# The end of a last pass over adjacency blocks, reordered so that the first half of the output tiles is complete before the second half of the last five tiles is summed

## The chip, the cores and the metric

The kernel runs on one core of a Trainium2 chip (trn2). The metric is the device time of one execution in microseconds; the median of three runs is given. Times inside an execution are counted from the start of its span, the stretch from its first to its last instruction.

## The reference

The reference is a graph network of four blocks over 3,125 nodes with 256 features and 50,000 edges. Each block normalizes the rows, applies a rectifier, and adds the result of one graph layer to x. The last two are:

```python
h = jnp.maximum(_layernorm(x, axis=-1), 0.0)
x = x + relu(segment_sum(edge_weight[:, None] * (h @ W2)[src], dst))      # _L2_gnn_ref
h = jnp.maximum(_layernorm(x, axis=-1), 0.0)
feat_n = h * norm_out[:, None]
rst = concatenate([segment_sum(feat_n[src], dst), segment_sum(edge_attr, dst)], 1) @ W3
x = x + relu(rst * norm_in[:, None] + bias3)                              # _L3_gnn_ref
return x
```

norm_out and norm_in are the inverse square roots of the out- and in-degree, at least 1. The lines are condensed from the two layer functions and their calls.

## The kernel before

The nodes are padded to 25 tiles of 128 rows (T = 25) and ranked by in-degree. A segment sum is done in one of two ways. A **gather pass** fetches, in 416 rounds, one row of 1 KB for each of 128 nodes with an indirect DMA of POOL (L799) into one of the slots of the buffer G, and VectorE folds each round into the accumulator acc (L1794), with its edge weight in the third layer. A **dense pass** multiplies by the adjacency matrix, which the kernel builds itself and keeps in DRAM in two column halves: adj_ranked0 for the output tiles 0 to 12, adj_ranked1 for the output tiles 13 to 24 (HALVES, HALF_T = 13). A block is the part of one source tile in one half: 128 x 1664 or 128 x 1536 bf16 values, 426 or 393 KB.

The fourth layer's segment sum is dense, and it is done beside the third layer's gather. The gather finishes the tiles from the last (24) to the first. The q-th finished tile is tile_at(q) = 24 - q. For each q, VectorE makes the new x and its moments (`moments`, L2185 to L2189), then the scales (`scales`, L2195 to L2197); ScalarE normalizes (L1172); TensorE transposes it (L1547) and multiplies it by the weights (L1551); and the product is split into three bf16 parts whose sum has fp32's precision. ScalarE copies part one (L1182), VectorE subtracts it (`first_rest`, L2204), ScalarE copies part two (L1165), and VectorE subtracts again for part three (`third_part`, L2209). The semaphore part3 counts tiles that have all three.

The dense pass takes the source tiles in seven GROUPS of positions q: 0-3, 4-7, 8-11, 12-15, 16-19, 20-22 and 23-24. One group in one half is a **group pass** (`group(j, hb)` of TensorE, L1537). For every output tile of the half it does three matmuls (one for each part) for each source tile of the group, 128x128 by 128x256. Two output tiles share one PSUM bank. VectorE adds the finished sums of a pass, scaled by norm_in, to the second half of H (`group_sums`, L2217) and counts `made`, which TensorE waits on before it writes the bank again. The semaphore `sums` counts the output tiles that TensorE has summed, over all passes.

The order is written by hand. TensorE runs group j's first half after tile g[-1] + 1 and its second half after tile g[-1] + 3, at the end after tile 24: so the last passes are group 4's second half, (tile q = 23), group 5's first half, (tile q = 24), group 5's second half, group 6's first half, group 6's second half. VectorE's order around the end of the gather is: fold the rounds of turn 25, first part; third_part(22); sums of group 4's second half; the last eight folds; moments(24), first_rest(23), scales(24), third_part(23); sums of group 5's first half; first_rest(24), third_part(24); sums of group 5's second half; `spilled_rows` (nothing but two marks where no node exceeds its cap); sums of group 6. In the last passes `last_tile` (L2250) follows each tile's sum: out = max(H, 0) + x, and increments `out`.

The blocks of a pass are loaded by SP (L658) into `last_block[0..3]`, four buffers inside wreg behind the weights. The load of group j in a half waits for every output tile of the pass before:

```python
w(sp, L["ro"]["sums"], j * T + a)
sp.wait_ge(ranked[b], 16 * uses[b])
sp.dma_start(last_block[b][:, 0:(z - a) * P], adj_ranked[hb][t * P:(t + 1) * P, :])
```

POOL's queue after the gather holds only `scatter("ro", out, ...)` (L731): 25 indirect DMAs, tile 0 first, each after its `out` count, each writing 128 rows of 1 KB to the output.

Of the kernel before, what the change touches and what calls it, by code (L numbers as in the profile page):

```python
# [8 lines left out]
BF16 = mybir.dt.bfloat16  # L9
# [4 lines left out]
P = 128  # L14
# [3 lines left out]
def build_gnn(nc, x_in, src_in, dst_in, attr_in, type_in, weight_in,  # L18
# [54 lines left out]
    with ExitStack() as ctx:  # L73
# [246 lines left out]
        def tile_at(p):  # L320

            return T - 1 - p
# [11 lines left out]
        def group_of(p):  # L334

            return next(j for j, g in enumerate(GROUPS) if p in g)
        last_block = [wreg[:, KH * HID + b * HW // 2:KH * HID + (b + 1) * HW // 2].bitcast(BF16) for b in range(NB)]
        assert UPPER + RING * 3 * D // 2 <= 9600 and KH * HID + NB * HW // 2 <= 3 * KH * HID

        def dense_out(t):  # L340

            j = t - HALVES[1][0] if t >= HALVES[1][0] else t
            return banks[j // 2][:, (j % 2) * D:(j % 2 + 1) * D]
# [91 lines left out]
        def w(eng, s, v):  # L435

            if not isinstance(v, int) or v > 0:
                eng.wait_ge(s, v)
# [90 lines left out]
        def _(sp):  # L529
# [119 lines left out]
                    adj_blocks(4)  # L649
            sp.wait_ge(ea["sum"], T)  # L650
            uses = [len(range(b, len(PASS) * BLOCKS, NB)) + LATER[b] for b in range(NB)]
            for j, group in enumerate(GROUPS):
                for hb, (a, z) in enumerate(HALVES):
                    for b, q in enumerate(group):
                        t = tile_at(q)
                        w(sp, L["ro"]["sums"], j * T + a)
                        sp.wait_ge(ranked[b], 16 * uses[b])
                        sp.dma_start(last_block[b][:, 0:(z - a) * P], adj_ranked[hb][t * P:(t + 1) * P, :])\  # L658
                            .then_inc(ranked[b], 16)
                        uses[b] += 1  # L660


        @block.gpsimd
# [523 lines left out]
        def _(pe):  # L1187
# [337 lines left out]
            def group(j, hb):  # L1525

                a, z = HALVES[hb]
                pe.wait_ge(S["part3"], GROUPS[j][-1] + 1)
                for b in range(len(GROUPS[j])):
                    uses[b] += 1  # L1530
                    pe.wait_ge(ranked[b], 16 * uses[b])
                for t in range(a, z):
                    if (t - a) % 2 == 0:
                        w(pe, S["made"], j * T + min(t - a + 2, HALF_T) if hb else (j - 1) * T + min(HALF_T + t + 2, T))
                    for b, q in enumerate(GROUPS[j]):
                        for m in range(3):
                            mm = pe.matmul(dense_out(t), last_block[b][:, (t - a) * P:(t - a + 1) * P], last_part(q, m),  # L1537
                                           start=b == 0 and m == 0 and (t - a) % 2 == 0, stop=b == len(GROUPS[j]) - 1 and m == 2,
                                           skip_group_check=True)
                    mm.then_inc(S["sums"], 1)  # L1540

            for q in range(T):
                t = tile_at(q)
                pe.wait_ge(S["rows"], q + 1)
                w(pe, S["rest"], q)
                for k in range(KD):
                    mm = pe.transpose(ps_m[:, k * P:(k + 1) * P], H[:, t, k * P:(k + 1) * P], ident[:, :])  # L1547
                mm.then_inc(S["turned"], 1)
                pe.wait_ge(S["lhs"], q + 1)
                for k in range(KD):  # L1550
                    mm = pe.matmul(ps_m[:, D:2 * D], tile_T[:, q % 2, k * P:(k + 1) * P], wl3[:, k, :], start=k == 0, stop=k == KD - 1)  # L1551
                mm.then_inc(S["mm"], 1)
                for j, g in enumerate(GROUPS[:-1]):
                    if q == g[-1] + 1:
                        group(j, 0)
                    if q == min(g[-1] + 3, T - 1):
                        group(j, 1)
            group(len(GROUPS) - 1, 0)
            group(len(GROUPS) - 1, 1)


        @block.vector
        def _(ve):
# [647 lines left out]
            def group_sums(j, hb, each=None):  # L2211

                a, z = HALVES[hb]
                w(ve, S6["made"], j * T + a)
                for t in range(a, z):
                    ve.wait_ge(S6["sums"], j * T + min(a + (t - a) // 2 * 2 + 2, z))
                    ve.scalar_tensor_tensor(out=H[:, t, D:2 * D], in0=dense_out(t), scalar=norm_in[:, t:t + 1],  # L2217
                                            in1=H[:, t, D:2 * D], op0=ALU.mult, op1=ALU.add).then_inc(S6["made"], 1)
                    if each and t > a:
                        each(t - 1)  # L2220
                if each:
                    each(z - 1)

            def beside_gather(i, h):

                if (i, h) == (0, 1):
                    attribute_rows(range(0, 16))
                if (i, h) == (1, 0):
                    attribute_rows(range(16, T))
                if h:  # L2230
                    if 0 <= i - 3:
                        third_part(i - 3)
                    if 1 <= i <= T - 1:
                        moments(i - 1)
                else:
                    if 0 <= i - 2:
                        scales(i - 2)
                    if 0 <= i - 3:
                        first_rest(i - 3)
                for j, group in enumerate(GROUPS):  # L2240
                    if (i, h) == (group[-1] + 5, 0):
                        group_sums(j, 0)
                    if (i, h) == (group[-1] + 6, 1):
                        group_sums(j, 1)
            rounds(5, D, "weighted", turns=RI, hook=beside_gather)

            def last_tile(t):

                ve.wait_ge(S6["made"], (len(GROUPS) - 1) * T + t + 1)
                ve.scalar_tensor_tensor(out=acc256[:, t, :], in0=H[:, t, D:2 * D], scalar=0.0, in1=x[:, t, :],  # L2250
                                        op0=ALU.max, op1=ALU.add).then_inc(S6["out"], 1)
            moments(T - 1)
            first_rest(T - 2)
            scales(T - 1)
            third_part(T - 2)
            group_sums(len(GROUPS) - 2, 0)
            first_rest(T - 1)
            third_part(T - 1)
            group_sums(len(GROUPS) - 2, 1)
            spilled_rows(6, D, "scaled", H[:, :, D:2 * D])  # L2260
            for hb in range(2):
                group_sums(len(GROUPS) - 1, hb, last_tile)


# [24 lines left out]
```

## Time and profile before

| what | value |
|---|---|
| three runs, median | 2727.65 us |
| three runs, lowest and highest | 2726.73 and 2732.61 us |
| profiled execution, own time | 2731.91 us |
| profiled execution, span | 2729.9 us |
| granted TensorE clock, mean | 0.838 |
| PE / DVE / POOL busy | 74% / 59% / 55% of the span |
| ACT busy | 20% of the span |

The profiled execution is one more execution, 4.26 us above the median of the three. Its own time holds 2.0 us that lie outside the span. PE is TensorE's matmuls, DVE is VectorE, ACT is ScalarE, and SPq is the DMA issuing of SyncE. The busy shares are means over a kernel of many stages; the change touches only the last one, some 100 us long, so it has to be read in that stretch.

### The profile page before, as it was taken

Reading aid. Unit: us, or ns where it says so; the run is one execution under the profiler, and the core shown is the slowest. Engines: PE = TensorE matmul, PEld = TensorE weight load, DVE = VectorE, ACT = ScalarE, POOL = GpSimd, SP = SyncE. Lnnn points to the kernel's source line nnn. Section 1 sums busy time; section 2 is a strip of 40 time slices with the busy share of each in tenths; the row PEclk is TensorE's granted clock in tenths of the full one; section 3 lists DMA queues with packets and bytes.
Section 4 is the critical chain, followed back from the end, with each engine's and each line's share of the span. In section 5 each row is a group of like instructions: output and inputs, shape, how many; then the busy total and the mean of one; then the engine's idle time right before and its main releaser. Section 6 shows DMA issues by size and latency. Waiting matters only on the chain.

```text
span 2729.9 us, 32404 instructions
## 1 busy us (share of the span) xinstructions
PE 2012.1 (74%) x10914; PEld 1294.1 (47%) x10968; DVE 1607.7 (59%) x2953; ACT 549.2 (20%) x1121; POOL 1508.4 (55%) x1487
## 2 busy tenths in 40 slices
PE   4999355546743988997999999888999315654565
PEld 3555243434313877543444444336887214543454
DVE  8793666653356878025687888754023555565663
ACT  1344133322124433321111111020012000100100
POOL 0145777777774432237677777700012777777753
PEclk9999555558876999998999999999999557877777
DMA  4335566674436987137777887813333334444452
GB/s 135 123 141 177 169 168 162 166 185 150 144 108 201 320 289 270 58 122 226 232 248 248 246 255 249 238 48 132 100 103 98 102 105 151 147 129 151 128 124 88
DMA packets 244436, 452.89 MB, mean 166 GB/s; under 512 B 117900, under 2 KB 148116, under 8 KB 237489
## 3 DMA queue, kind: packets, MB, share of 16 engines
q0 software_dynamic: 88016, 283.11, 34.8%
q1 hardware_dynamic: 62494, 109.50, 11.9%
q10 hardware_dynamic: 93764, 58.28, 7.1%
q8 instruction: 83, 1.36, 0.2%
q14 instruction: 79, 0.65, 0.1%
HBM read 357.41 MB, written 93.43 MB: 165 GB/s over the span
## 4 chain that ended last, share of the span: by engine, by line
PE 18%; POOL 12%; DMA 10%; DVE 8%; issue 7%; DVEq 1%; ACT 0%; SPq 0%; POOLq 0%; ACTq 0%
POOL G L799 12%; DMA G<-table_hp,idx 5%; PE ps_o L1458 5%; PE ps_o L1410 4%; DMA G<-table,idx 4%; DVE acc L1800 3%; PE ps_T L1458 2%; DVE acc L1794 2%; PE ps_o L1366 2%; DVE H L2217 1%; PE ps_T L1537 1%; PE ps_o L1537 1%; PE ps_T L1393 1%; DMA wreg<-adj_ranked 1%; DVE acc L1835 1%
## 5 line engine op out<-in xcount | busy, mean ns | idle before, releaser
L799 POOL DMA_INDIRECT G<-table,idx x832 | 844.9, 1015 | 259.0 <-issue 208.7
L1800 DVE TENSOR_TENSOR acc<-acc,G 128x256 f32 (+1 forms) x832 | 465.4, 559 | 345.6 <-DMA G<-table,idx 172.9
L799 POOL DMA_INDIRECT G<-table_hp,idx x416 | 430.0, 1034 | 141.7 <-issue 87.4
L1410 PE MATMUL ps_o<-x,wreg 128*128 128x512 bf16 x1832 | 408.1, 381 | 9.9 <-DVE x L2075 4.0
L1794 DVE SCALAR_TENSOR_TENSOR acc<-G,wt,acc 128x256 f32 x416 | 201.6, 485 | 215.0 <-DMA G<-table,idx 148.5
L1410 PEld LDWEIGHTS ps_o<-x,wreg 128*128 128x128 bf16 x1875 | 184.1, 98 | 239.0 <-issue 20.1
L1458 PE MATMUL ps_o<-acc,G 128*128 128x256 bf16 x1700 | 264.4, 273 | 0.0
L731 POOL DMA_INDIRECT table<-H,node_of x25 | 24.0, 962 | 315.0 <-ACT H L1138 314.7
L1547 PE MATMUL ps_m<-ident,H 128*128 128x128 f32 x50 | 14.0, 373 | 225.2 <-ACT H L1172 225.2
L1273 PE MATMUL ps_o<-wreg 128*128 128x100 bf16 x588 | 117.7, 370 | 82.5 <-DVE wreg L1911 82.5
L1220 PE MATMUL ps_o<-wreg,tile_T 128*128 128x512 f32 x400 | 177.9, 595 | 0.0
L1458 PEld LDWEIGHTS ps_o<-acc,G 128*128 128x128 bf16 x1700 | 167.0, 98 | 20.0
L1458 PE MATMUL ps_o<-H,G 128*128 128x256 bf16 x850 | 149.8, 275 | 0.0
L1537 PE MATMUL ps_o<-acc,wreg 128*128 128x256 bf16 x1275 | 141.5, 273 | 0.0
L2058 DVE TENSOR_TENSOR H<-ps_o,H 128x512 f32<-128x512 f32 x181 | 123.7, 683 | 30.0 <-PE ps_o L1410 28.3
L1458 PE MATMUL ps_T<-acc,G 128*128 128x256 bf16 x800 | 131.2, 277 | 12.4 <-issue 12.4
L1458 PE MATMUL ps_T<-H,G 128*128 128x256 bf16 x400 | 77.3, 281 | 84.0 <-DMA G<-adj,node_of 75.2
L1273 PEld LDWEIGHTS ps_o<-wreg 128*128 128x128 bf16 x588 | 86.1, 148 | 108.8 <-DVE wreg L1911 85.7
L1537 PEld LDWEIGHTS ps_o<-acc,wreg 128*128 128x128 bf16 x1275 | 124.8, 98 | 14.5
L1911 DVE TENSOR_TENSOR wreg<-acc,tile_T 128x2048 bf16<-128x2048 bf16 x104 | 109.4, 1104 | 28.2 <-PE ps_o L1273 20.8
L1537 PE MATMUL ps_T<-acc,wreg 128*128 128x256 bf16 x600 | 92.6, 331 | 44.4 <-DVE acc L2209 18.4
L745 POOL DMA_INDIRECT G<-adj,node_of x50 | 53.6, 1072 | 128.3 <-PE ps_o L1458 54.8
(303 smaller groups left out, 2964.4 us busy)
## 6 DMA issues: line engine op xcount, KB each, us to landing
table<-G ACTq DMA_DIRECT2D x25, 1024.0 KB, 4.0
wreg<-adj_ranked SPq DMA_DIRECT2D x63, 384.0 KB, 4.6
G<-table,idx POOLq DMA_INDIRECT x832, 2.8
adj<-wreg ACTq DMA_DIRECT2D x13, 800.0 KB, 5.4
adj_ranked<-G SPq DMA_DIRECT2D x25, 416.0 KB, 6.9
G<-adj_ranked SPq DMA_DIRECT2D x25, 416.0 KB, 3.2
wreg<-adj_ranked SPq DMA_DIRECT2D x25, 416.0 KB, 5.3
adj<-acc ACTq DMA_DIRECT2D x12, 800.0 KB, 5.9
```

The lines of the kernel that those rows point to most:

```text
L745: po.indirect_dma_start(out=adj_in[k % NB][:, 0:(z - a) * P], out_offset=None, in_=adj[hb][:, :], in_offset=bass.IndirectOffsetOnAxis(ap=n ...
L799: po.indirect_dma_start(out=gathered(width, h, u), out_offset=None, in_=table, in_offset=bass.IndirectOffsetOnAxis(ap=idx[:, kind, r:r + 1 ...
L1220: mm = pe.matmul(ps_o[c][:, :], tile_T[:, s, k * P:(k + 1) * P], w0[:, k, c * HID:(c + 1) * HID], start=k == 0, stop=k == KD - 1)
L1273: mm = pe.matmul(banks[bank % 7][:, 0:16 * T].rearrange("p (h c) -> p h c", c=16)[:, :, 4 * n:4 * n + 4], lo_one[b][:, :, 4 * g + n], hi_o ...
L1366: mm = pe.matmul(bank[:, :], H[:, tile_at(q), k * P:(k + 1) * P], w_y[:, k, :], start=False, stop=last and k == KH - 1)
L1410: mm = pe.matmul(sum_bank(j, t)[:, :], piece_of(m, n, z - a)[:, b, (t - a) * P:(t - a + 1) * P], set_part(SETS[j][n - 1 - b], k), start=b ...
L1458: mm = pe.matmul(dense_out(t), adj_in[k % NB][:, (t - a) * P:(t - a + 1) * P], part(n, m, of), start=s == 0 and m == 0 and (t - a) % 2 == ...
L1537: mm = pe.matmul(dense_out(t), last_block[b][:, (t - a) * P:(t - a + 1) * P], last_part(q, m), start=b == 0 and m == 0 and (t - a) % 2 == ...
L1794: return ve.scalar_tensor_tensor(out=view[:, t, :], in0=row, scalar=weight, in1=view[:, t, :], op0=ALU.mult, op1=ALU.add)
L1800: return ve.tensor_tensor(view[:, t, :], view[:, t, :], row, ALU.max if kind == "max" else ALU.add)
L1911: ve.tensor_tensor(made, of[:, window, some].unsqueeze(1).to_broadcast([P, columns, 16]), iota_rep[:, 0:columns, :], ALU.is_equal).then_in ...
L2058: ins = ve.tensor_tensor(H[:, t, :], bank[:, :], H[:, t, :], ALU.add)
```

## The change

TensorE's and VectorE's work of the last two groups is put in another order, and SP's loads with it.

- Group 5's first half (tiles q = 20 to 22) stays where it is.
- Then comes one pass over the first half with the two tiles q = 23 and 24 (`end(0, ...)`): the output tiles 0 to 12 are complete after it.
- Then comes one pass over the second half with all five tiles q = 20 to 24 (`end(1, ...)`), where there were two passes, of three tiles and of two.
- SP loads, when group 4 is done, four first-half blocks (q = 20 to 23) into last_block[0..3]; when the gather's last fold is done, the first-half block of q = 24 and the second-half blocks of q = 20 to 22 into the gather's buffer G (end_block[0..3]); and when group 5's first half is summed, the second-half blocks of q = 23 and 24 into last_block[0..1].
- VectorE takes first_rest(24) and third_part(24) inside the sums of group 5's first half, behind its output tiles 5 and 7; spilled_rows comes right behind these sums.

```diff
+        end_block = [G[:, :, :].rearrange("p b f -> p (b f)").bitcast(BF16)[:, b * HW:(b + 1) * HW] for b in range(4)]
+        SUMS5 = (len(GROUPS) - 2) * T
...
-            for j, group in enumerate(GROUPS):
+            for j, group in enumerate(GROUPS[:-2]):
...
+            sp.wait_ge(L["ro"]["sums"], SUMS5)
+            for b in range(4):
+                sp.wait_ge(ranked[b], 16 * uses[b])
+                block_to(last_block[b], ranked[b], T - 5 + b, 0)
+                uses[b] += 1
+
+            sp.wait_ge(acc_done, 3 * PER_PASS)
+            sp.wait_ge(kept, 32)
+            block_to(end_block[3], kept, T - 1, 0)
+            for b in range(3):
+                sp.wait_ge(ranked[b], 16 * uses[b])
+                block_to(end_block[b], ranked[b], T - 5 + b, 1)
+
+            sp.wait_ge(L["ro"]["sums"], SUMS5 + HALF_T)
+            sp.wait_ge(ranked[3], 16 * uses[3])
+            block_to(last_block[0], ranked[3], T - 2, 1)
+            sp.wait_ge(kept, 48)
+            block_to(last_block[1], kept, T - 1, 1)
...
-                    if q == min(g[-1] + 3, T - 1):
+                    if q == g[-1] + 3 and j < len(GROUPS) - 2:
                         group(j, 1)
-            group(len(GROUPS) - 1, 0)
-            group(len(GROUPS) - 1, 1)
+
+            def end(hb, made, sources):
+
+                a, z = HALVES[hb]
+                for t in range(a, z):
+                    if (t - a) % 2 == 0:
+                        pe.wait_ge(S["made"], made + min(t - a + 2, HALF_T))
+                    for b, (q, block) in enumerate(sources):
+                        for m in range(3):
+                            mm = pe.matmul(dense_out(t), block[:, (t - a) * P:(t - a + 1) * P], last_part(q, m),
+                                           start=b == 0 and m == 0 and (t - a) % 2 == 0, stop=b == len(sources) - 1 and m == 2,
+                                           skip_group_check=True)
+                    mm.then_inc(S["sums"], 1)
+            pe.wait_ge(S["part3"], T)
+            pe.wait_ge(ranked[3], 16 * (uses[3] + 1))
+            pe.wait_ge(kept, 48)
+            end(0, SUMS5, [(T - 2, last_block[3]), (T - 1, end_block[3])])
+            for b in range(3):
+                pe.wait_ge(ranked[b], 16 * (uses[b] + 1))
+            pe.wait_ge(ranked[3], 16 * (uses[3] + 2))
+            pe.wait_ge(kept, 64)
+            end(1, SUMS5 + HALF_T, [(T - 5 + b, end_block[b]) for b in range(3)] + [(T - 2, last_block[0]), (T - 1, last_block[1])])
...
-            group_sums(len(GROUPS) - 2, 0)
-            first_rest(T - 1)
-            third_part(T - 1)
-            group_sums(len(GROUPS) - 2, 1)
+
+            def last_parts(t):
+                if t == 4:
+                    first_rest(T - 1)
+                if t == 6:
+                    third_part(T - 1)
+            group_sums(len(GROUPS) - 2, 0, last_parts)
+            ve.wait_ge(S6["made"], SUMS5 + HALF_T)
             spilled_rows(6, D, "scaled", H[:, :, D:2 * D])
-            for hb in range(2):
-                group_sums(len(GROUPS) - 1, hb, last_tile)
+            group_sums(len(GROUPS) - 1, 0, last_tile, SUMS5 + HALF_T)
+            group_sums(len(GROUPS) - 1, 1, last_tile, SUMS5 + 2 * HALF_T)
```

`block_to(to, s, q, hb)` is the load that stood in SP's loop, as a function. `group_sums` takes the count of `made` and `sums` from which it starts as an argument.

## Rows read from the trace of the kernel before

**Rows 1.** The page's header and its chain, shares of the span

```profile
span 2729.9 us, 32404 instructions
PE 18%; POOL 12%; DMA 10%; DVE 8%; issue 7%; DVEq 1%; ACT 0%; SPq 0%; POOLq 0%; ACTq 0%
```

**Rows 2.** The chain from 2625 us on: start us, us, what

```profile
2634.82 7.95 DMA G<-table,idx
...
2661.30 4.30 DMA wreg<-adj_ranked
```

**Rows 3.** POOL's timeline, output issues (first two, two later, last): start us, busy us

```profile
2689.76 1.08 POOL L731 DMA_INDIRECT out_dram<-acc,node_of  x1 [43.85 <-DVE acc L2250]
2691.15 1.13 POOL L731 DMA_INDIRECT out_dram<-acc,node_of  x1 [0.31 <-issue]
...
2698.70 0.98 POOL L731 DMA_INDIRECT out_dram<-acc,node_of  x1 [0.30 <-issue]
2699.99 0.99 POOL L731 DMA_INDIRECT out_dram<-acc,node_of  x1 [0.30 <-issue]
...
2723.07 0.98 POOL L731 DMA_INDIRECT out_dram<-acc,node_of  x1 [0.30 <-issue]
```

**Rows 4.** TensorE's timeline from 2644 us: start us, busy us, [idle before, releaser]

```profile
2644.78 6.77 PE L1537 MATMUL ps_T<-acc,wreg 128*128 128x256 bf16 x36 [12.61 <-DVE H L2217]
2651.38 9.01 PE L1537 MATMUL ps_o<-acc,wreg 128*128 128x256 bf16 x81
2660.22 0.38 PE L1547 MATMUL ps_m<-ident,H 128*128 128x128 f32 x2
...
2665.85 6.48 PE L1537 MATMUL ps_T<-acc,wreg 128*128 128x256 bf16 x36 [3.64 <-DMA wreg<-adj_ranked]
2672.16 8.02 PE L1537 MATMUL ps_o<-acc,wreg 128*128 128x256 bf16 x72
2684.87 4.21 PE L1537 MATMUL ps_T<-acc,wreg 128*128 128x256 bf16 x24 [4.69 <-DMA wreg<-adj_ranked]
2688.92 6.06 PE L1537 MATMUL ps_o<-acc,wreg 128*128 128x256 bf16 x54
```

**Rows 5.** VectorE's timeline from 2654 us, and one row of ScalarE's

```profile
2654.23 0.48 DVE L1794 SCALAR_TENSOR_TENSOR acc<-G,wt,acc 128x256 f32 x1 [0.21 <-DVE acc L1794]
...
2657.83 0.43 DVE L2209 TENSOR_TENSOR acc<-acc 128x256 bf16<-128x256 f32 x1 [0.97 <-ACT acc L1165]
2658.18 1.65 DVE L2217 SCALAR_TENSOR_TENSOR H<-ps_T,norm_in,H 128x256 f32<-128x256 f32 x4
...
2663.27 0.41 DVE L2204 TENSOR_TENSOR acc<-ps_m,acc 128x256 f32<-128x256 f32 x1
2663.71 0.42 ACT L1165 ACTIVATE acc<-acc 128x256 bf16<-128x256 f32 x1 [0.75 <-DVE acc L2204]
2664.16 0.43 DVE L2209 TENSOR_TENSOR acc<-acc 128x256 bf16<-128x256 f32 x1 [0.48 <-ACT acc L1165]
...
2687.70 0.88 DVE L2217 SCALAR_TENSOR_TENSOR H<-ps_T,norm_in,H 128x256 f32<-128x256 f32 x2 [6.59 <-PE ps_T L1537]
2688.49 0.41 DVE L2250 SCALAR_TENSOR_TENSOR acc<-H,x 128x256 f32<-128x256 f32 x1
```

**Rows 6.** Windows: after ACT come POOL busy, granted TensorE clock, DMA share, GB/s

```profile
2630.00:2640.00 10.00, 1.70 (x10) 0.99 (x7) 2.37 (x5) 1.04 (x3) 7.56 (x9) 0.83 0.86 210
2660.00:2665.00 5.00, 1.74 (x10) 1.03 (x7) 4.11 (x11) 1.46 (x4) 0.00 (x0) 0.89 0.66 232
2665.00:2670.00 5.00, 4.15 (x20) 2.93 (x21) 0.05 (x1) 0.00 (x0) 0.00 (x0) 0.50 0.01 4
2681.00:2685.00 4.00, 0.13 (x1) 0.13 (x2) 0.11 (x3) 0.00 (x0) 0.00 (x0) 0.93 0.67 213
```

**Rows 7.** SP's block loads between 2655 and 2670 us, the three of group 5's second half

```profile
L658 SPq DMA_DIRECT2D wreg<-adj_ranked x3: 319/382/382, 2660.4 to 2661.3; - x3
DMA to landing us min/median/max: 3.1/3.6/4.3
```

More of the change, by code:

```diff
@@ L337, in build_gnn @@
         last_block = [wreg[:, KH * HID + b * HW // 2:KH * HID + (b + 1) * HW // 2].bitcast(BF16) for b in range(NB)]
+        end_block = [G[:, :, :].rearrange("p b f -> p (b f)").bitcast(BF16)[:, b * HW:(b + 1) * HW] for b in range(4)]
+        SUMS5 = (len(GROUPS) - 2) * T
+        assert GROUPS[-2] == range(T - 5, T - 2) and GROUPS[-1] == range(T - 2, T)
         assert UPPER + RING * 3 * D // 2 <= 9600 and KH * HID + NB * HW // 2 <= 3 * KH * HID
@@ L651, in _, with block_to @@
             uses = [len(range(b, len(PASS) * BLOCKS, NB)) + LATER[b] for b in range(NB)]
-            for j, group in enumerate(GROUPS):
+            def block_to(to, s, q, hb):
+                a, z = HALVES[hb]
+                t = tile_at(q)
+                sp.dma_start(to[:, 0:(z - a) * P], adj_ranked[hb][t * P:(t + 1) * P, :]).then_inc(s, 16)
+            for j, group in enumerate(GROUPS[:-2]):
                 for hb, (a, z) in enumerate(HALVES):
                     for b, q in enumerate(group):
-                        t = tile_at(q)
                         w(sp, L["ro"]["sums"], j * T + a)
                         sp.wait_ge(ranked[b], 16 * uses[b])
-                        sp.dma_start(last_block[b][:, 0:(z - a) * P], adj_ranked[hb][t * P:(t + 1) * P, :])\
-                            .then_inc(ranked[b], 16)
+                        block_to(last_block[b], ranked[b], q, hb)
                         uses[b] += 1
+            sp.wait_ge(L["ro"]["sums"], SUMS5)
[14 more added lines that the diff above has]
+            block_to(last_block[1], kept, T - 1, 1)
         @block.gpsimd
@@ L1555, in _ @@
                         group(j, 0)
-                    if q == min(g[-1] + 3, T - 1):
+                    if q == g[-1] + 3 and j < len(GROUPS) - 2:
                         group(j, 1)
-            group(len(GROUPS) - 1, 0)
-            group(len(GROUPS) - 1, 1)
+            def end(hb, made, sources):
+                a, z = HALVES[hb]
+                for t in range(a, z):
[16 more added lines that the diff above has]
+            end(1, SUMS5 + HALF_T, [(T - 5 + b, end_block[b]) for b in range(3)] + [(T - 2, last_block[0]), (T - 1, last_block[1])])
         @block.vector
@@ L2209, in third_part, with group_sums @@
                 ve.tensor_tensor(last_part(q, 2), last_rest(q), last_part(q, 1), ALU.subtract).then_inc(S6["part3"], 1)
-            def group_sums(j, hb, each=None):
+            def group_sums(j, hb, each=None, before=None):
                 a, z = HALVES[hb]
-                w(ve, S6["made"], j * T + a)
+                if before is None:
+                    before = j * T + a
+                w(ve, S6["made"], before)
                 for t in range(a, z):
-                    ve.wait_ge(S6["sums"], j * T + min(a + (t - a) // 2 * 2 + 2, z))
+                    ve.wait_ge(S6["sums"], before + min((t - a) // 2 * 2 + 2, z - a))
                     ve.scalar_tensor_tensor(out=H[:, t, D:2 * D], in0=dense_out(t), scalar=norm_in[:, t:t + 1],
@@ L2242, in beside_gather @@
                         group_sums(j, 0)
-                    if (i, h) == (group[-1] + 6, 1):
+                    if (i, h) == (group[-1] + 6, 1) and j < len(GROUPS) - 2:
                         group_sums(j, 1)
@@ L2247, in last_tile @@
             def last_tile(t):
-                ve.wait_ge(S6["made"], (len(GROUPS) - 1) * T + t + 1)
+                ve.wait_ge(S6["made"], SUMS5 + HALF_T + t + 1)
                 ve.scalar_tensor_tensor(out=acc256[:, t, :], in0=H[:, t, D:2 * D], scalar=0.0, in1=x[:, t, :],
```

## The prediction

> **What bounds the kernel now.** I read the page's header and chain first, then the chain, the timelines and windows of the last 100 us, since the diff reaches nothing earlier. The gather of the last pass is paced by POOL and the DMA engines and ends with the fold at 2654.23 [rows 5]. Behind it stands an end of 75 us [rows 1, 2], in three parts. Until 2665.85 TensorE sums the first half of group 5 (13 tiles x 9 = 117 matmuls, 36 + 81 in the rows) and works the last tile's products [rows 4]. From there come three passes of 108, 78 and 72 matmuls, each started by a block load that is issued only when the pass before has freed its buffers: 4.30 us of the first such load stands in the chain [rows 2]. And from 2689.76 POOL issues the 25 output rows [rows 3].
>
> The reader is to see this in rows 3: there is no wait between the first and the last output issue. 24 intervals take 2723.07 - 2689.76 = 33.31 us, 1.39 us each, and every one is preceded only by its 0.30 us of issue. The span ends 2729.9 - 2723.07 = 6.8 us after the last issue. So once the first output row is ready, the kernel needs 33.3 + 6.8 = 40.1 us, and what TensorE does in that time is hidden as long as no row comes late. The gain or loss of this change is therefore the shift of one moment, the first output issue, provided POOL is not starved later.
>
> **What the change does, step by step.** The matmuls stay 258: before 12 x 9 + 13 x 6 + 12 x 6, after 13 x 6 + 12 x 15. Twelve evictions of VectorE at 0.41 us go (4.9 us) [rows 5], off the deciding path, since POOL is slower than VectorE there. What moves is the order: the first 13 tiles need only group 5's first half and 78 matmuls of tiles T-2 and T-1. They no longer wait for group 5's second half nor for a block load behind it.
>
> 1. A fourth block at 2630. SP now issues four first-half blocks, not three, while the gather runs. The engines are 0.86 busy there and the gather's landing of 7.95 us is itself in the chain [rows 2, 6], so I let the added block delay the gather. Its price in engine time: three second-half blocks fill 0.66 x 5 = 3.3 us, two fill 0.67 x 4 = 2.7 us [rows 6], so 1.1 to 1.34 each, and 13/12 of that for a first-half block: 1.2 to 1.45. I take 1.3, nearest to the two-block row in which nothing else ran; the ends are 0 (idle slots absorb it) and 2.6 (twice, if it spoils the gather's order). Everything from the fold that releases group 5 on shifts by 1.3: group 5's first half starts at 2644.78 + 1.3 and ends at E = 2660.22 + 1.3 = 2661.5 [rows 4]. The Trainium skill (DMA: Bandwidth & Descriptors, "Issuing engines are not separate DMA queues") says that transfers of all issuers run on the same 16 engines and interleave. That speaks against the change, and the busy 0.86 agrees. By its figure of 436 GB/s the 426 KB would cost an estimated 0.98 us, and the sum would come out 0.3 us lower.
>
> 2. The last tile. After E nothing changes up to VectorE's rest of tile T-1: E + 3.05 (2663.27 - 2660.22) [rows 4, 5]. Then two evictions now come between it and the third part. Before, rest to end of third part took 2664.59 - 2663.27 = 1.32 us with ScalarE's copy of 0.42 between; after, 0.41 + 2 x 0.41 + 0.43 = 1.66, which also covers the copy. So the third part ends at E + 4.7, 0.3 later than before. The evictions of group 5's first half start at 2657.83 + 0.43 + 1.3 = 2659.6. Six are done before the rest is ready, VectorE waits, and the last five end at E + 4.7 + 2.05 = E + 6.8. That wait lies behind no output yet; who waits for it is TensorE's bank reuse, and that needs only tiles 0 and 1 first.
>
> 3. Blocks. When the gather is done (2654.7 + 1.3 = 2656.0), SP issues T-1's first half and three second-half blocks into the gather's buffers. Their landing median of 3.6, at most 4.3 us for three [rows 7], plus four issues of 0.4, gives 2662, before E + 4.8 = 2666.3. I count them at nothing. Cover: the group-5 pass and the last tile; without it they would cost 4.3 us once. The two blocks at E land by 2666.5 and are needed 11 us later. Behind SP's new waits only these loads are queued. POOL's queue holds nothing new.
>
> 4. The first pass of the new end starts at E + 4.8. The clock: it was at the lower level (0.50, 1.2 GHz) in 2665-2670, after a stretch in which TensorE had only the last tile's products [rows 6]. The gap after is alike (5.6 us before, 4.8 after), so I take the lower level. In the slow pair before, 12 matmuls from 2684.87 reached VectorE at 2687.70: 2.83 us [rows 4, 5]. The new first pair is 12 matmuls too: VectorE at E + 7.63, past its E + 6.8. From there to POOL's first issue was 2689.76 - 2687.70 = 2.06 us [rows 3, 5]. First output: E + 9.7 = 2671.2.
>
> Against 2689.76 that is 18.6 us earlier. The same by parts: from the end of group 5's first half to the first output issue it was 2689.76 - 2660.22 = 29.5 and becomes 9.7. Of the 19.8 gone, 14.4 are group 5's second half (2665.85 to its end 2672.16 + 8.02 = 2680.2), 4.7 the load behind it (to 2684.87) and 0.8 the first load's excess over the last tile's split (5.6 against 4.8). The added block takes 1.3 back.
>
> 5. Is POOL fed? At the higher level 72 matmuls take 8.02 us, 0.111 each [rows 4]. The first pass costs 12 x 0.236 slow, a few more slow, then 0.111: about 11 us, to 2677.4. The second, 180 x 0.111 = 20.0, to 2697.4. The last tile is ready some 2.2 us later (five VectorE operations of 0.41 and a release), at 2699.6. POOL reaches it at 2671.2 + 33.3 = 2704.5. Slack at the last tile is 4.9 us less the 0.9 us to issue; at tile 13 it is larger (ready 2682.2, reached 2689.3). VectorE's two operations of 0.41 a tile are far below 1.39. So POOL is the bound all through.
>
> **Sum.** Span 2671.2 + 33.3 + 6.8 = 2711.3, against 2729.9. The profiled execution's own time is 2731.91, 2.0 around its span, so after 2713.3. The median of the three runs, 2727.65, lies 4.3 below that execution; I subtract the same 18.6: **2709.0 us**. A difference under 0.2%, 5.5 us, can't be told from none here.
>
> **Rivals.**
> - A, starved POOL. If TensorE stays at the lower level through the whole first pass, 78 x 0.236 = 18.4 instead of 11, the second pass ends at 2704.7, the last row is issued at 2707.8, and the span is 2714.6: 3.3 above my sum, median 2712.4. For: the runs behind a gap all begin slow (36 matmuls in 6.77, 36 in 6.48). Against: what follows them runs at 0.111 each time [rows 4]. Chance 0.12.
> - B, more gain. The added block is free and the clock stays high over the gap. First pair at VectorE's own end, 0.8 earlier; with 1.3, the sum is 2.1 lower: median 2706.9. For: the gap is 0.8 us shorter than before. Against: rows 6. Chance 0.13.
> - C, slower. The clock stays at the lower level to the end: 258 x 0.236 = 60.9, from 2666.3 to 2727.2; the last tile 2.2 later, issue 0.9, and 6.8 to the end make 2737.1, 7.2 slower. It decides from the point where TensorE ends later than 2723.07 - 3.1 = 2720.0, that is 53.7 us for 258 matmuls: with 28.6 at the full rate, 25.1/0.125 = some 200 of them slow. Against: no run in rows 4 stays slow beyond its first 36 matmuls. Chance 0.02.
> - D, the change doesn't bring its order forward: a block in the gather's buffers comes so late that the first pass waits. It would have to land later than 2666.3, 10 us after issue; then each us is one us. At 14 us of lateness, no difference. The longest block landing here is 4.3 behind the gather [rows 7]. Or the fourth block holds up the gather more: with 2.6 for 1.3, median 2710.3. Chance 0.05 for anything beyond 5 us.
>
> **How the numbers follow.** The forecast itself, 18.6 with its terms within 2 us, has 0.68. The unknown costs reach from B (2706.9) to A with the dearer block (2713.7); a median moves by some 3 us by itself, as 2726.73 to 2732.61 show. The range 2703.5 to 2715.0 holds the forecast, A and B, and leaves out C and D. Faster by over 0.2% needs a gain above 5.5 us: forecast, A, B and part of D, 0.95. Same 0.03, slower 0.02.
>
> **What would show it.** In the profile after: four block issues at 2630; VectorE's last fold near 2655.5; group 5's first half ending near 2661.5; T-1's third part ending near 2666.2, with 2.7 us of waiting ahead of its rest; first output issue near 2671.2; 25 issues about 1.39 apart with nothing but issue time between them; TensorE done near 2697. Wrong would be: a stall among the output issues (A), a first pass that waits for a block (D), a first issue later than 2675, or output issues at a pace of over 1.5 us now that more of TensorE's and VectorE's work lies beside them.

## The result and the profile after

Five runs of the changed kernel have a median of 2710.53 us (2706.99 to 2714.17), five of the kernel before on the same chip 2727.65 (2726.16 to 2732.61). The ratio is 0.9933, 95% interval 0.9921 to 0.9944. The forecast was 2709.0, a ratio of 0.9932. The same pair was compared again on two of the three chips of the experiments, as changed_again and changed_third: ratio 0.9917 (0.9902 to 0.9931) and 0.9932 (0.9918 to 0.9945). The first of these is a little below the 0.992 to 0.9945 that was expected of it.

The page of the changed kernel, header and chain:

```profile
span 2706.5 us, 32383 instructions
PE 23%; POOL 12%; DMA 7%; issue 6%; DVE 6%; DVEq 1%; ACT 0%; ACTq 0%
```

DMA has lost 3 points and PE won 5: the chain no longer passes through block loads but through two TensorE passes. That PE share is no bound, as a run below shows.

TensorE's timeline (start us, busy us) of the changed kernel:

```profile
2643.79 5.91 PE L1563 MATMUL ps_T<-acc,wreg 128*128 128x256 bf16 x36 [10.79 <-DVE H L2265]
2649.54 9.01 PE L1563 MATMUL ps_o<-acc,wreg 128*128 128x256 bf16 x81
2658.38 0.38 PE L1573 MATMUL ps_m<-ident,H 128*128 128x128 f32 x2
...
2662.75 0.50 PE L1593 MATMUL ps_T<-acc,wreg 128*128 128x256 bf16 x3 [2.38 <-DVE acc L2255]
...
2690.27 0.82 PE L1593 MATMUL ps_o<-acc,wreg 128*128 128x256 bf16 x6
```

VectorE's:

```profile
2653.35 0.48 DVE L1840 SCALAR_TENSOR_TENSOR acc<-G,wt,acc 128x256 f32 x1 [0.21 <-DVE acc L1840]
...
2661.16 0.42 DVE L2250 TENSOR_TENSOR acc<-ps_m,acc 128x256 f32<-128x256 f32 x1 [1.43 <-ACT acc L1208]
...
2662.28 0.41 DVE L2255 TENSOR_TENSOR acc<-acc 128x256 bf16<-128x256 f32 x1
2662.61 2.04 DVE L2265 SCALAR_TENSOR_TENSOR H<-ps_o,norm_in,H 128x256 f32<-128x256 f32 x5
2664.71 0.06 DVE L1851 MEMSET mark<- 1x1 f32 x1
...
2665.02 0.88 DVE L2265 SCALAR_TENSOR_TENSOR H<-ps_T,norm_in,H 128x256 f32<-128x256 f32 x2
```

POOL's, of the output issues the first two, a later one and the last:

```profile
2667.09 1.03 POOL L757 DMA_INDIRECT out_dram<-acc,node_of  x1 [21.36 <-DVE acc L2298]
2668.42 1.01 POOL L757 DMA_INDIRECT out_dram<-acc,node_of  x1 [0.31 <-DVE acc L2298]
...
2671.03 1.15 POOL L757 DMA_INDIRECT out_dram<-acc,node_of  x1 [0.30 <-issue]
...
2699.59 0.99 POOL L757 DMA_INDIRECT out_dram<-acc,node_of  x1 [0.30 <-issue]
```

The reader is to see what answers to [rows 3 to 5]. Group 5's first half ends at 2658.38 (E), the new pass starts 4.37 us later and waits for no block. The first output issue is at E + 8.71, where it was at E + 29.54, and the 25 issues follow each other at 1.35 us with 0.30 of issue between them. TensorE is done at 2691.1, 8.5 us before POOL's last issue.

This profile's span is 23.4 us shorter, more than the medians differ. The parts, by differences of such rows: 2.0 lie ahead of the 25th last fold of the gather, where the diff changes nothing, and are chance; the gather from the start of that fold to the end of its last one is 1.1 longer; last fold to first output issue is 35.05 - 13.26 = 21.8 shorter; the issues 33.31 - 32.50 = 0.8 shorter; the end is 0.1 longer. Since single executions scatter by 3 us and more, the experiments are read by such distances, and their times only beside them. The distances, in us, are worked out from the timelines of each profile. A fold distance starts where the 25th last fold starts; "last fold" is the end of the last one; "group 5" is the start of its first half. In e8 and e10 E lies inside group 5's first half, so their "E to first output" is not comparable with the other rows.

| kernel | 25th last fold to last fold | 25th last fold to group 5 | last fold to first output | E to first output | first to last output |
|---|---|---|---|---|---|
| before | 35.4 | 25.5 | 35.1 | 29.5 | 33.3 |
| changed, three profiles | 36.5, 36.8, 36.2 | 26.4, 26.8, 25.9 | 13.3, 13.3, 14.6 | 8.7, 8.7, 9.3 | 32.5, 32.5, 32.1 |
| e1_fourth_late | 34.5 | 23.8 | 14.0 | 9.3 | 32.0 |
| e2_three_more | 39.4 | 33.3 | 17.3 | 8.7 | 32.5 |
| e3_second_split | 36.3 | 25.8 | 14.1 | 9.3 | 36.7 |
| e4_old_order | 36.4 | 25.3 | 23.5 | 19.8 | 33.0 |
| e5_unused_loads | 37.1 | 25.2 | 12.2 | 9.4 | 32.1 |
| e6_36_matmuls | 36.5 | 26.2 | 12.5 | 8.7 | 32.6 |
| e7_108_matmuls | 37.1 | 26.9 | 13.2 | 8.7 | 40.2 |
| e8_last_tile_early | 35.7 | 25.5 | 11.2 | 8.3 | 31.9 |
| e10_both | 35.8 | 24.5 | 11.2 | 8.3 | 31.9 |

### The profile page after: what moved, and what is told of

It is laid out like the page before. It is cut to its first block, busy times and chain, and to the rows that moved or that the text cites. A ratio compares the mean times of both kernels' runs of the same rounds, so it can differ in the third digit from the quotient of the medians.

```text
span 2706.5 us, 32383 instructions
## 1 busy us (share of the span) xinstructions
PE 2006.0 (74%) x10914; PEld 1292.1 (48%) x10968; DVE 1603.7 (59%) x2941; ACT 549.2 (20%) x1121; POOL 1510.3 (56%) x1487
## 4 chain that ended last, share of the span: by engine, by line
PE 23%; POOL 12%; DMA 7%; issue 6%; DVE 6%; DVEq 1%; ACT 0%; ACTq 0%
POOL G L825 12%; PE ps_o L1436 8%; PE ps_o L1484 5%; DMA G<-table,idx 3%; DMA G<-table_hp,idx 3%; PE ps_T L1484 2%; DVE acc L1846 2%; PE ps_T L1419 2%; PE ps_o L1392 2%; DVE acc L1840 2%; DVE H L2265 1%; PE ps_o L1593 1%; DVE acc L1881 1%; PE ps_m L1522 1%; PE ps_T L1392 0%
## 5 line engine op out<-in xcount | busy, mean ns | idle before, releaser
L1957 DVE TENSOR_TENSOR wreg<-acc,tile_T 128x2048 bf16<-128x2048 bf16 x104 | 109.4, 1104 | 28.2 <-PE ps_o L1299 20.8
L1563 PE MATMUL ps_o<-acc,wreg 128*128 128x256 bf16 x1101 | 122.0, 273 | 0.0
L1573 PEld LDWEIGHTS ps_m<-ident,H 128*128 128x128 f32 x50 | 6.7, 176 | 234.2 <-ACT H L1198 218.0
L1563 PEld LDWEIGHTS ps_o<-acc,wreg 128*128 128x128 bf16 x1101 | 107.7, 98 | 12.5
```

What stands on the lines that cost most here:

```text
L1957: ve.tensor_tensor(made, of[:, window, some].unsqueeze(1).to_broadcast([P, columns, 16]), iota_rep[:, 0:columns, :], ALU.is_equal).then_in ...
```

## The experiments

The theory: the end of the kernel is the first output issue plus POOL's 25 issues; the change brings that first issue forward by the order of the passes and by loads that wait for no pass, and pays with a block load beside the gather. All edits are of the changed kernel, and all runs below had five rounds. The first four ran on one chip, the next four on a second, the last three on a third. The ratios are to the kernel before on the same chip. The changed kernel itself did not run on the chip of the first four (e1 to e4), so their ratios are held against its ratios on other chips.

### Order or loads: e4_old_order

```diff
+            end(1, SUMS5, [(T - 5 + b, end_block[b]) for b in range(3)])
             end(0, ...two tiles...)
-            end(1, ...five tiles...)
+            end(1, SUMS5 + T, [(T - 2, last_block[0]), (T - 1, last_block[1])])
```

The counts that TensorE and VectorE wait on follow.

> The changed kernel's blocks and buffers with the order of the kernel before: group 5's second half ahead of the first half of q = 23 and 24. No pass waits for a load behind the pass before it. This takes the gain apart into loads and order. Theory: from the end of group 5's first half, 2.1 us of the last tile's products, 108 matmuls at 0.111 = 12.0, the first pair 1.3 to 2.8, and 2.1 to the issue: first output issue 17.5 to 19 us after that end, against 29.5 before and 8.7 in the changed kernel. So the loads are worth some 11 of the 20.8 us and the order some 9 to 10; time 9 to 10 us above the changed kernel. Rival (the loads are hidden anyway and the order is all): 14 us or more above it. Other rival (the loads are all): within 3 us of it.

Measured: 2723.16 us, ratio 0.9963 (0.995 to 0.9976). First output at E + 19.8, a little above the 17.5 to 19 expected. TensorE's timeline:

```profile
2663.22 1.13 PE L1577 MATMUL ps_m<-wreg,tile_T 128*128 128x256 f32 x4 [0.47 <-ACT tile_T L1203]
2666.76 4.09 PE L1593 MATMUL ps_T<-acc,G 128*128 128x256 bf16 x36 [2.41 <-DMA G<-adj_ranked]
2670.69 8.02 PE L1593 MATMUL ps_o<-acc,G 128*128 128x256 bf16 x72
```

The three blocks in the gather's buffers were issued at the last fold, and here the pass that needs them starts first and waits 2.4 us for them. In the changed kernel the two-tile pass hides that wait. Of the 20.8 us by which the change shortens the stretch from E to the first output, 9.7 come from the loads and 11.1 from the order, which counts the hiding of the 2.4 us as the order's. Both rivals fall: neither part is all of it. The ratio to the kernel before is 0.9963 where the changed kernel has 0.9917 to 0.9933 on other chips: the order is worth 8 to 13 us of the time.

### Is the merged second-half pass worth anything: e3_second_split

```diff
-            end(1, SUMS5 + HALF_T, [three sources] + [two sources])
+            end(1, SUMS5 + HALF_T, [three sources])
+            end(1, SUMS5 + 2 * HALF_T, [two sources], T - HALF_T)
```

> The changed kernel, but the second half of the last five tiles is summed in two passes again (three tiles, then two), with the same blocks and buffers. The same 258 matmuls, twelve evictions more. Theory (POOL's 25 output issues are the bound after the first one): first output issue unchanged, 8.7 us after the end of group 5's first half; output tile 13 ready some 12 us later than in the changed kernel (108 matmuls of 0.111 come ahead), about 2686 in its frame against 2685.3 at which POOL wants it, so a stall of 0 to 2 us once among the output issues, and none behind it since the tiles then come every 0.8 us. Time 0 to 2 us above the changed kernel. Rival (the merged pass itself brings the gain, by fewer evictions or by TensorE being done earlier): time above by 5 us or more.

Measured: 2712.89 us, ratio 0.9937 (0.9919 to 0.9955), which overlaps all three intervals of the changed kernel. POOL's timeline:

```profile
2679.96 0.98 POOL L757 DMA_INDIRECT out_dram<-acc,node_of  x1 [0.30 <-issue]
2684.92 0.98 POOL L757 DMA_INDIRECT out_dram<-acc,node_of  x1 [3.97 <-DVE acc L2299]
2686.20 1.08 POOL L757 DMA_INDIRECT out_dram<-acc,node_of  x1 [0.30 <-issue]
```

One stall of 3.7 us above the usual 0.30 stands ahead of output tile 13, and none of that kind behind it; a small one of 0.7 stands ahead of tile 1. From the first to the last output it is 36.7 us, 4.2 to 4.6 more than in the changed kernel. That misses the 0 to 2 expected and comes near the 5 of the rival. Part of it is the clock: in this profile the first pass ran its first 28 or so matmuls at the lower level (three in 0.85 us, not 0.49), which delays tile 13 by an estimated 3 us. What was expected of the bound holds, by the place of the stall: behind tile 13 the twelve evictions and the later end of TensorE cost nothing. What the merged pass brings is that tile 13 doesn't wait for 108 matmuls of another pass.

### How much slack TensorE has: e7_108_matmuls and e6_36_matmuls

```diff
             end(0, SUMS5, ...)
+            for m in range(108):      # 36 in e6_36_matmuls
+                pe.matmul(ps_m[:, 0:D], last_block[3][:, 0:P], last_part(T - 2, 0), start=True, stop=True)
```

> The changed kernel with 108 more matmuls of the same shape, into a PSUM bank that nobody reads, between the first-half pass and the second-half pass: 108 x 0.109 = 11.8 us of TensorE. Theory (POOL's output issues are the bound, TensorE has slack behind them: 7 us at output tile 13, 5.7 at tile 24 in the profile of the changed kernel): the first output issue stays, one stall of 4 to 5 us stands ahead of tile 13 and one or several small ones until tile 24, and the time rises by 11.8 - 5.7 = 6.1 us, ratio to changed_again 1.0022. Rival (the chain of the changed kernel's profile, which walks back through TensorE's second-half pass, is the true bound): the full 11.8 us, ratio 1.0044.

> As the run with 108 added matmuls, but 36, some 3.9 us. With 108 the outputs took 40.2 us from first to last issue where they took 32.5, 7.7 more for 11.8, so the slack found there is 4.1 us; it ends at tile 22, whose row VectorE puts out only behind the first sum of the pair after it. Theory: 36 matmuls stay within it, first to last issue 32.5 to 33, time as changed_third within 1 us. Rival (every us of TensorE counts in proportion, 7.7/11.8): 2.5 us more.

Measured with 108: 2718.11 us, ratio 0.9946 (0.9931 to 0.996), against 0.9917 for the changed kernel on that chip: 0.29% or 7.9 us, with an uncertainty of some 6 us that leaves both forecasts open; the profile decides. With 36: 2709.41, ratio 0.9921 (0.9907 to 0.9934) against 0.9932: no rise, and 32.6 us from first to last output. POOL's timeline with 108:

```profile
2688.10 0.98 POOL L757 DMA_INDIRECT out_dram<-acc,node_of  x1 [0.30 <-issue]
2693.27 0.98 POOL L757 DMA_INDIRECT out_dram<-acc,node_of  x1 [4.18 <-DVE acc L2300]
2696.07 0.98 POOL L757 DMA_INDIRECT out_dram<-acc,node_of  x1 [1.82 <-DVE acc L2300]
...
2709.17 1.12 POOL L757 DMA_INDIRECT out_dram<-acc,node_of  x1 [1.00 <-DVE acc L2300]
2710.60 0.99 POOL L757 DMA_INDIRECT out_dram<-acc,node_of  x1 [0.30 <-issue]
2711.89 0.98 POOL L757 DMA_INDIRECT out_dram<-acc,node_of  x1 [0.30 <-issue]
```

and VectorE's:

```profile
2705.41 0.41 DVE L2300 SCALAR_TENSOR_TENSOR acc<-H,x 128x256 f32<-128x256 f32 x1
2707.56 0.48 DVE L2267 SCALAR_TENSOR_TENSOR H<-ps_o,norm_in,H 128x256 f32<-128x256 f32 x1 [1.73 <-PE ps_o L1593]
2707.96 0.42 DVE L2300 SCALAR_TENSOR_TENSOR acc<-H,x 128x256 f32<-128x256 f32 x1
```

From the first to the last output it took 7.7 us more for 11.8 of TensorE, neither the 6.1 of the theory nor the 11.8 of its rival. The theory's mechanism holds; its slack of 5.7 us was taken at tile 24, and another tile has less. `last_tile` lags one tile: the row of tile 22 is put out at 2707.96 only, behind the first sum of the next pair, for which VectorE waits 1.73 us. Its POOL issue is the one at 2709.17, and two more follow. In the changed kernel's first profile tile 22 can be issued at about 2692.8 and POOL takes it at 2697.01: 4.2 us of slack, and 11.8 - 4.2 = 7.6. The 3.9 us of 36 matmuls stay inside, as measured. The second-half pass, through which the chain of the page walks back, is thus no bound as long as it is less than 4.2 us later.

### What the fourth block costs the gather: e1_fourth_late, e2_three_more, e5_unused_loads

e1_fourth_late loads q = 23's first half after the gather, e2_three_more loads three of the four blocks twice, e5_unused_loads adds four loads that nobody waits for.

```diff
-            for b in range(4):                       # e1_fourth_late
+            for b in range(3):
...
+            for b in range(3):                       # e2_three_more, behind the four
+                sp.wait_ge(ranked[b], 16 * uses[b])
+                block_to(last_block[b], ranked[b], T - 5 + b, 0)
+                uses[b] += 1
...
+            for k in range(4):                       # e5_unused_loads, behind the four
+                sp.wait_ge(ld["x2"], 16 * (k + 1))
+                sp.dma_start(wreg[:, KH * HID + NB * HW // 2:3 * KH * HID].bitcast(BF16), adj_ranked[1][0:P, :]).then_inc(ld["x2"], 16)
```

> The changed kernel with one load moved: the first-half block of q = 23 is issued after the gather's last fold, not beside the gather. Theory of the prediction (the fourth block costs the gather 1.3 us): from the first block issue to the last fold in the profile 1.3 us less than in the changed kernel (25.8 to 24.5), like the 24.3 of the kernel before; time 1.3 us lower. Rival (the block goes into idle slots): no difference in the time beyond its noise of some 3 us, and the landing of the critical gather stays at 7.6 to 8.0 us, as it was with three and with four blocks. In either case the first pass with tiles q = 23 and 24 still starts within 5 us of the end of group 5's first half, since the block lands by then.

> The changed kernel with the suspected cost enlarged: behind the four block loads beside the gather, three of them are loaded once more into the same buffers, seven in all. Theory (1.2 to 1.45 us of engine time a block, all of it paid by the gather): the last fold and everything behind it 3 x 1.3 = 3.9 us later, ratio to the kernel before some 0.9948 where the changed kernel had 0.9933, time about 2714. Rival (idle slots absorb blocks): nothing, unless the second loads land after group 5's first half wants to start, some 14 us after the first issue; then TensorE shows a wait on them.

> The changed kernel with four more loads beside the gather that nobody reads or waits for: 393 KB each, one after the other, into a free piece of wreg, the first as soon as the four real ones are issued. Theory (1.1 to 1.34 us of engine time a block, paid by the gather): last fold, and all behind it, 4.4 to 5.4 us later, as far as they land before the gather ends (4 x 5 us = 20 us, the gather needs 25). From the first block issue to the last fold some 30.5 us where the kernel with four blocks had 25.2 to 26.1. Ratio to changed_again 1.0016 to 1.002. Rival (a block costs the gather nothing): both as in changed_again, within 1 us in the profile. TensorE shows no wait on a block ahead of group 5 in either case.

Measured: e1 2712.86 us, ratio 0.9925 (0.991 to 0.994); e2 2718.63, ratio 0.9947 (0.9931 to 0.9962); e5 2712.46, ratio 0.9932 (0.9919 to 0.9945) against 0.9917 on its chip. e1's time can't be told from the changed kernel's. The first column of the table shows a difference, on average: with three blocks beside the gather it is 35.4, 34.5 and 35.8 (before, e1, e10_both), mean 35.2; with four it is 35.7 to 37.1 in eight profiles (all others but e2 and e5), mean 36.4. By these means the fourth block costs 1.2 us, for 1.3 forecast. The evidence is thin: the two ranges overlap by 0.1, and e8 and e10_both, which differ in this load alone, have 35.7 and 35.8. Up to the start of group 5's first half, where the forecast's shift begins, the means are 24.6 and 26.1, 1.5 us apart, and e8 and e10_both 1.0. The stretch is taken from a fold ahead of the block loads. From the block issue to the last fold e1 has 24.3 us and the changed kernel 25.8 to 26.5, as expected, but the block issue moves against the folds by itself (13 to 17 folds were left behind it), so that this proves less.

The enlarged cost went another way than the theory had it. In e2's one profile the three loads again cost 39.4 - 36.4 = 3.0, or 1.0 each, not 1.3; and TensorE waited for them, which was the exception named:

```profile
2657.95 5.96 PE L1567 MATMUL ps_T<-acc,wreg 128*128 128x256 bf16 x36 [17.57 <-DMA wreg<-adj_ranked]
```

Group 5's first half started 6.9 us behind the fold that releases it, not 1.9. So e2's time doesn't separate theory and rival. In e5 the four unused loads did not all lie beside the gather. Their row, VectorE's last fold, and TensorE's first two-tile matmuls:

```profile
L676 SPq DMA_DIRECT2D wreg<-adj_ranked x4: 319/320/601, 2638.9 to 2665.8; - x4
DMA to landing us min/median/max: 2.9/6.0/14.9
2662.21 0.48 DVE L1844 SCALAR_TENSOR_TENSOR acc<-G,wt,acc 128x256 f32 x1 [0.21 <-DVE acc L1844]
2670.37 0.49 PE L1597 MATMUL ps_T<-acc,wreg 128*128 128x256 bf16 x3 [2.81 <-DMA G<-adj_ranked]
```

They were issued at 2638.9, 2653.8, 2662.8 and 2665.8 and took 14.9, 9.0, 3.0 and 2.9 us to land. The last fold ended at 2662.7, so only the first two were beside the gather. By the theory two cost 2.2 to 2.7 us. The distance is 37.1 - 36.4 = 0.6 above the mean, which e7 has without them, and group 5's first half started 25.2 us behind the 25th last fold, not later than in the changed kernel. So no cost of the two loads can be told from nothing, as the rival has it, and the theory of a fixed price in engine time fell, by this one profile. They did hold up SP: it issued the end blocks 3.5 us after the last fold. The pass waited 2.8 us for them, but in the changed kernel it waits 2.4 for the third part, and it started at E + 4.85, where it started at E + 4.37: 0.5 later. The median is 3.4 us above the changed kernel's; the intervals overlap, and the profile has no such cost behind the 25th last fold, so it stays open whether that is chance. What sets the price of a block, 1.2 or 1.0 by the means above in a bunch and nothing that shows alone, stays open too.

### Bringing the first output forward: e8_last_tile_early and e10_both

```diff
-                        group(j, 0)
+                        group(j, 0, {11: lambda: turn_rows(T - 1), 12: lambda: multiply_rows(T - 1)} if j == 5 else None)
...
-            group_sums(len(GROUPS) - 2, 0, last_parts)
-            ve.wait_ge(S6["made"], SUMS5 + HALF_T)
             spilled_rows(6, D, "scaled", H[:, :, D:2 * D])
-            group_sums(len(GROUPS) - 1, 0, last_tile, SUMS5 + HALF_T)
+            for t in range(11):
+                add_sum(t, min(t // 2 * 2 + 2, HALF_T))
+                if t == 5:
+                    first_rest(T - 1)
+                if t == 7:
+                    third_part(T - 1)
+            add_sum(0, HALF_T + 2)
+            add_sum(1, HALF_T + 2)
+            put_out(0, 12)
+            put_out(1, 13)
+            add_sum(11, HALF_T)
+            add_sum(12, HALF_T)
...
```

add_sum and put_out are the two statements of group_sums and last_tile. e10_both adds the edit of e1_fourth_late.

> The changed kernel with the start of the outputs brought forward: TensorE works the last tile's products inside group 5's first half, ahead of its tiles 11 and 12, and not behind them; and VectorE adds the first pair of the first-half pass and puts it out before it evicts group 5's tiles 11 and 12; its marks come ahead of the evictions. Theory (everything hangs on the first output issue): third part of the last tile some 1 us earlier, first output issue 1.5 to 2 us earlier after the last fold than in changed_again, the 25 issues behind it as long as before, time 1.5 to 2 us lower, ratio to changed_again some 0.9994, which the times alone can't tell from 1 but the profile's distances can. Rival (the start is held by something else, the block loads into the gather's buffers): TensorE waits for the block of q = 24 ahead of its pass, and the gain is under 0.5 us.

> The two that shortened the path, together: the fourth block loaded after the gather, and the last tile's products and the first pair's output brought forward. Theory: 1.5 us less from the 25th fold before the last to the last fold (34.5 to 35.4), last fold to first output issue 11.2 where the changed kernel has 13.3, if T-2's and T-1's first-half blocks land within 7.5 us of the last fold, which the landings of 3.7 to 6.7 us so far allow; the rest unchanged. Together 3.6 us below changed_third, ratio 0.9987. Rival (the later block becomes the wait): TensorE waits for a block ahead of the first-half pass and the distance from last fold to first output is 12 or more.

> The changed kernel once more, as the measure for the other runs of this chip and as a second sample of where its clock and its gather stand. If the time is set as the first profile showed: first output issue 8.7 us after the end of group 5's first half with the clock at the higher level, or 9.5 to 9.7 with the lower one; last issue some 32.5 us behind it. Ratio to the kernel before 0.992 to 0.9945.

> The changed kernel a third time, the measure for the two others. From the 25th fold before the last to the last fold 36 to 37 us, from the last fold to the first output issue 13.3, first to last output issue 32.5.

Measured: e8 2707.85 us, ratio 0.9913 (0.9899 to 0.9927), changed kernel on that chip 2709.08, ratio 0.9917. e10 2706.73, ratio 0.9907 (0.9894 to 0.9921), changed kernel on that chip 2712.32, ratio 0.9932 (0.9918 to 0.9945). TensorE's timeline of e8:

```profile
2662.62 0.44 PE L1576 MATMUL ps_m<-ident,H 128*128 128x128 f32 x2 [0.72 <-ACT H L1198]
2662.90 1.15 PE L1565 MATMUL ps_o<-acc,wreg 128*128 128x256 bf16 x9
2663.88 1.03 PE L1583 MATMUL ps_m<-wreg,tile_T 128*128 128x256 f32 x4
2664.74 1.15 PE L1565 MATMUL ps_o<-acc,wreg 128*128 128x256 bf16 x9
2667.29 0.50 PE L1602 MATMUL ps_T<-acc,wreg 128*128 128x256 bf16 x3 [1.40 <-DVE acc L2264]
```

The last tile's products now stand between the passes of tiles 11 and 12, and the two-tile pass waits for the third part, not for a block. Last fold to first output is 11.2 in both, 2.1 below the changed kernel's 13.3. With the fourth block late, the gather's distance is 35.8, 0.6 below the mean of 36.4, not 1.5, and from the 25th last fold to the first output it is 46.9 us in e8 and e10 alike: in e10's profile group 5's first half started 1.0 us sooner, but took 1.1 longer, with its first 36 matmuls in 6.85 us, not 5.49. A gain of the later block is thus not shown. Both run below the two kernels compared here, but only e10's gain over the changed kernel (0.25%, expected 0.13%) is more than a scatter of the medians, and its interval still overlaps the other. changed_third took 14.6 us from last fold to first output, not the 13.3 expected of it: 0.6 more behind E, at the lower clock of step 4 below, and 0.7 ahead of it, where group 5's first half took 15.6 us, not 14.6.

## Why the prediction was right, point by point

**The bound.** Right: POOL's 25 issues after the first one. e7 and e6 show TensorE's slack behind it, e3 shows one stall ahead of tile 13 and none from there. Their length was 32.5, 32.5 and 32.1 us in place of 33.3. An output issue takes mostly 1.15 us beside VectorE's output operations and 0.99 alone (rows of POOL above), though the first three took 0.99 to 1.03 beside them; in the second half TensorE spreads these operations over more time. The Trainium skill (SBUF — State Buffer, "Who interferes with whom") says that a VectorE instruction with two SBUF inputs contends with a GpSimd instruction that reads SBUF; L2298 has two. The usual 1.15 against 0.99 agrees with it, the first three issues don't, and no run isolates it.

**Step 1, the fourth block.** The forecast of 1.3 is near the difference of the means, 1.2, but the profiles overlap and one pair shows nothing, so it isn't shown well; the prediction's other estimate, 0.98, fits no worse. As a fixed price in engine time it fell with e5. E came at 2658.4, not 2661.5: in that profile 2.0 us of it lie ahead of the change, 0.9 are a shorter stretch at the lower clock in group 5's first half (14.59 us from start to E, 15.44 before), and 0.3 the gather (that pass started 1.0 us later against the folds, not 1.3).

**Step 2, the last tile.** The third part ended at E + 4.31, not E + 4.7. The term mis-sized is mainly the time to the rest: E + 2.78, not 3.05, since VectorE no longer comes from an eviction when the part is there. It waited 1.43 us ahead of the rest, not 2.7, because E came 1.0 us nearer to the last fold than before.

**Step 3, blocks.** Hidden, as said. But their landing was 3.7 to 6.7 us, not 4.3 at most, which rows of three loads could not show for four. e4 shows what an uncovered one costs, 2.4 us. In e5 the loads, 3.5 us late, delayed the pass by 0.5.

**Step 4, the clock.** This step failed in two profiles of three. The prediction had the lower level at the start of the new pass. In the first profile of the changed kernel (window, time, then the busy times; the clock is the third number from the end):

```profile
2660.00:2662.00 2.00, 0.37 (x2) 0.00 (x0) 0.84 (x3) 1.04 (x3) 0.00 (x0) 1.00 0.91 286
2662.00:2664.00 2.00, 1.25 (x12) 1.13 (x13) 2.00 (x6) 0.03 (x1) 0.00 (x0) 1.00 0.30 120
```

and in the third, where the pass starts at 2663.64 (first profile 2662.75), with its second three matmuls, which took 0.85 us, not 0.49:

```profile
2662.00:2664.00 2.00, 0.36 (x2) 0.28 (x3) 1.95 (x6) 0.43 (x2) 0.00 (x0) 0.78 0.56 214
2664.26 0.85 PE L1593 MATMUL ps_T<-acc,G 128*128 128x256 bf16 x3
```

After the same 4.4 us without a dense pass the clock was at 2.4 GHz in one execution and at 1.2 GHz in another. Rival B had this part right. Over all eight profiles in which this gap was left as it is, the pass began at the higher level in five and at the lower in three (changed_third, e1, e3). What decides between them is not shown. At the higher level the first pair is there before VectorE has finished its evictions and marks, which end at E + 6.6, and the first output comes at E + 8.7; at the lower level it comes at E + 9.3, in place of 9.7.

**Step 5, the slack.** The forecast was 4.9 less 0.9, so 4.0 us, at the last tile. There it was 5.7; the tightest is tile 22 with 4.2, by the lag of `last_tile`. The size is right by luck, the place is not.

**The sum.** 18.6 us forecast, 18.3 by the ratio (0.9933), 17.1 by the medians. The misses partly cancel by luck: last fold to first output is 20.5 to 21.8 us shorter, not 19.8 [rows 3, 5], the outputs 0.8 to 1.2 shorter, and the gather 0.8 to 1.4 longer. These make some 21, of which the three ratios give back 18.3, 18.6 and 22.7, with intervals of 6 to 8 us in width. The profile of before is a single sample too.

## What to carry to other kernels

Look for the first issue of the queue that runs without a wait to the end: what other engines do behind it is hidden as far as their slack reaches (here 4.2 us), and a reordering is worth what it moves that one instruction. A chain that walks back through another engine shows who released last, not who has no slack; adding work there and seeing nothing is the test. When executions scatter by more than the effect, compare distances between the same events inside several profiles.

## What the runs showed that was not expected

Beside this gather two lone loads of 393 KB took 14.9 and 9.0 us to land and didn't slow it by anything that shows, while two more behind it took 3.0 and 2.9; bunched blocks of 426 KB cost 1.0 to 1.2 us each by the means. From 2640 to 2648, where its last issues stand, the gather kept the DMA engines 0.90 busy at 78 GB/s in the changed kernel, where blocks loaded alone reach 0.67 at 213 GB/s [rows 6]; what holds its packets was not tested.

```profile
2640.00:2648.00 8.00, 4.21 (x22) 3.10 (x23) 6.49 (x16) 0.00 (x0) 4.51 (x5) 0.53 0.90 78
```
